# Two-layer language-model tower on one core: five waits change place, and the loop over the sequences is written out

## The chip, the core and the metric

The kernel runs on one core of a Trainium2 chip. The metric is the time of one execution of the whole program on the device, in microseconds (us), the lower the better; times given for a kernel are medians of several executions. Engines are named as in the profile: PE (matrix products and transposes), PEld (its weight loads), DVE, ACT, POOL and SP; a name with a q, such as SPq, is that engine's sequencer, which issues DMAs and handles semaphores.

## What is computed

Four sequences of 512 tokens (model width 256, float32) go through two layers. The reference, cut to its steps:

```
h = embed(x)                      # 4 tables by token range, rows projected to 256
h = h + delta_attn(layernorm(h))  # short convolutions, delta rule in chunks, two FIR filters
                                  # (5 and 64 taps), gate MLP, output projection
h = h + peer(layernorm(h))        # product keys: two top-16 over 64 keys per head, top-16 of the
                                  # pairs, gelu(xn.down) * softmax, sum over the up rows
h = h + ssm(layernorm(h))         # scan 0.9*h + 0.1*b, gates, output projection
h = h + moe(layernorm(h))         # 2 shared experts, 15 routed experts, 3 taken per token
```

## The kernel before, in words

Each engine has its own program; semaphores order them. The program has a **head** for the first sequence (embedding, projections, convolutions, 64-tap filter; `first_head_*`), then four **rounds**, one for each sequence, and then a **routed stage** that runs all tokens through the routed experts in 38 tiles of 256 rows (`routed_*`).

A round runs attention (`attn_*`, from L894), product-key memory (`peer_*`, from L1313), the state-space layer (`ssm_*`, from L1640) and the shared experts with the routing (`moe_*`, from L1736). The first three rounds also carry, in the pauses of their own work, the head of the next sequence (`ahead` is true). They are the three turns of a hardware loop (`Fori`, L2189, L2201, L2216, L2229, L2245), the first with b = 0; the fourth round is written out behind the loop. In order of time a round is bracketed by a handshake:

- `finish_sequence` (L2116): DVE adds 1 to `iter_done` when its round is done and waits for `go_on`. PE, ACT and POOL wait for that first count, add theirs and wait for `go_on` too.
- `sequence_sync` (L2130): SP waits for the first count, stores the hidden rows to DRAM (L2136), and then calls `clear_round` (L2121). It waits for all four counts and resets, one by one, every semaphore of the list `names` that was not reset within the round (L2126): 114 after the head, 53 after each round. Only then comes `go_on` (L2127 resets `iter_done` just ahead of it).
- Behind `go_on`, POOL first sends the marks of the finished sequence (`scatter_marks`, L1903 to L1910: 12 indirect DMAs to `marks_d`, waited for) and then starts on the masked products of the new attention (L1306). In the same place the other engines begin: PE with the Gram products (L903), ACT with their copies (L1080), DVE with the token ids of the next sequence (`ids_vector`, L525, which waits for a small DMA, L523) and then the first masks (L1148, L1149). PE transposes these (L913), ACT copies them (L1084), and the first level of products (L926) needs all four copies and POOL's mask.

Other places that the change touches:

- `norm_vector` (L598) and `norm_scalar` (L617): DVE forms the variances (L601 to L604), ACT takes the root (L619), DVE the reciprocal (L606) and the normalised rows (L614).
- `sim_and_down` (L1313) is the order by hand in which PE and ACT interleave four kinds of work: `sim` n (scores, two for each of four token tiles, L1539 and L1508), `down` n (32 products with a table, L1559 and L1519), `turn` (transposes of the next sequence's normalised rows) and `qkv` n. `norm_scalar(act, 1)` stands at the beginning of ACT's part of `turn`.
- In `peer_vector` (L1333) DVE selects the top 16 of each head, one token tile after another (`t` = 0 to 3, L1350 to L1364). At t = 1 it first adds the next sequence's embedding (L585), takes its moments (L596) and runs the whole `norm_vector`, with its wait for ACT.
- `moe_vector` (L1819): DVE computes the slots (L1868) and marks (L1872), waits for the bias product and adds it to the hidden rows (L1876), then runs taps 46 to 63 of the 64-tap filter of the next sequence (`long_taps`, L817: 18 operations of L829 and one of L832), and then adds the shared experts' results (L1887, 8 times) as PE makes them (L1762).
- `moe_gpsimd` (L1893): POOL scatters the token rows to `rows_d` (12 indirect DMAs, L1898) and waits until they have landed.

Of the kernel before, what the change touches and what calls it, by code (L numbers as in the profile page):

```python
# [17 lines left out]
BATCH, T = 4, 512  # L18
# [88 lines left out]
def build(nc, ins, out):  # L107
    ctx = ExitStack()
    with ctx:
# [110 lines left out]
        marked, marks_begun = sem("marked"), sem("marks_begun")  # L220
# [12 lines left out]

        attn_names = names[names.index("gram_ps"):names.index("sim_ps")]
        peer_names = [n for n in names[names.index("sim_ps"):names.index("xz_ps")] if n not in ("up_ps", "shared_in")]
        first_ids, first_step, first_rows, first_embedded = (
# [361 lines left out]
        def norm_vector(dve, v, use, src, rms=False):  # L598
            v.settle()
# [4 lines left out]
            nc.vector.tensor_scalar(ln_ve[:, 0, :], ln_mv[:, :, 1], 1e-5, None, ALU.add).then_inc(S["ln_var"], 1)  # L604
            dve.wait_ge(S["ln_std"], use + 1)
# [535 lines left out]
        def attn_vector(dve, v, b, ahead):  # L1141
            V = nc.vector
            if ahead:
                ids_vector(dve, v, S["ids_in"], S["rows_ready"])

            for t in range(NT):
                dve.wait_ge(S["gram_ready"], 2 * (t // 2) + 2)
                v.link(V.tensor_tensor(U_m[:, t], M_T[:, t], spread(level_mask[:, 0, :], 1, H), ALU.mult))  # L1148
                V.tensor_tensor(U_m[:, t], spread(ident[:, :], 1, H), U_m[:, t], ALU.subtract).then_inc(S["u0_ready"], 1)  # L1149

# [162 lines left out]
        def sim_and_down(ahead):  # L1313
# [7 lines left out]
            if ahead:  # L1321
                yield "turn", 0
            yield from (("sim", n) for n in (6, 7))
            yield from (("down", n) for n in range(12, 16))
            for n in range(6):
                yield from (("down", 16 + 2 * n + k) for k in range(2))
# [4 lines left out]
            yield from (("down", n) for n in range(28, XC))  # L1331

        def peer_vector(dve, v, b, ahead):  # L1333
# [8 lines left out]
            for t in range(NT):  # L1342
                if t == 1 and ahead:
                    embed_vector(dve, v, S["embedded"], 0)
                    dve.wait_ge(S["turn_ps"], 2 * KD)
                    norm_vector(dve, v, 1, emb)
# [154 lines left out]
        def peer_scalar(act, ahead):  # L1501
            turn_scalar(act, xT, 1, 0, 1)
            for kind, n in sim_and_down(ahead):
# [6 lines left out]
                elif kind == "embed":  # L1510
                    embed_scalar(act, S["embedded"], 0)
                elif kind == "turn":
                    norm_scalar(act, 1)
# [305 lines left out]
        def moe_vector(dve, v, b, ahead):  # L1819
# [52 lines left out]
            V.tensor_copy(marks[:, :, :, 0].bitcast(F32), gate3).then_inc(S["marks_ready"], 1)  # L1872
            for half in range(2):
# [5 lines left out]
            if ahead:  # L1879
                long_taps(dve, v, TAP_CHUNKS[2], TAP_CHUNKS[3])  # L1880
# [438 lines left out]
```

## Time and profile before

| what | value |
|---|---|
| median of 3 executions | 2648.63 us (2646.74 to 2654.69) |
| the profiled execution, its own time | 2648.92 us |
| its span in the trace | 2646.8 us |
| mean granted clock of PE | 0.829 of full speed |
| busy: PE, DVE, ACT, POOL | 76%, 66%, 20%, 15% |
| rounds, from one `go_on` to the next | 142.5 to 696.6, 1256.1, 1818.2 and 2327.8 us |
| routed stage | 2327.8 to 2646.8 us |

Times inside the program are counted from the start of the span. The profiled execution takes 2.1 us more than its span, and 0.3 us more than the median of the three. Busy shares are averages over stages with different limits. In a row of the timeline the first number is the start, the second the duration of the group (of all its instructions where it ends in x16), and the bracket behind it is the idle time of the engine just before it and what ended that.

### The profile page before, as it was taken

How to read it: one execution, taken by the hardware profiler on the slowest of the kernel's cores; microseconds unless marked ns; L12 is line 12 of the kernel's file. 1: busy time of each engine (PE TensorE's matmuls, PEld its weight loads, DVE VectorE, ACT ScalarE, POOL GpSimd, SP SyncE). 2: the span in 40 equal slices, each digit the busy share in tenths (PEclk: the TensorE clock that was granted, in tenths of full speed). 3: DMA queues.
4: the chain of work that ended last, by engine and by line, in shares of the span. 5: the costliest groups of instructions: out<-in, count | busy, mean ns of one | idle time of the engine just before them, and what ended most of it. 6: DMA issues, size and time to landing. Idle time of an engine off the chain costs nothing. (4 is left out here: it accounts for less than half of the span.)

```text
span 2646.8 us, 36918 instructions
## 1 busy us (share of the span) xinstructions
PE 2009.4 (76%) x13224; PEld 1498.2 (57%) x13224; DVE 1752.8 (66%) x5806; ACT 532.1 (20%) x947; POOL 400.1 (15%) x336
## 2 busy tenths in 40 slices
PE   5678682899695764997886828995959179869997
PEld 3676331767592333865853317675924067458886
DVE  2875679996484699984746899864848995322221
ACT  1222231022122220031222310321223001212221
POOL 2033000001340000001530000013300000134443
PEclk9588786897797885988887958977979679789998
DMA  7301011022000101040010110220001010068886
GB/s 183 62 1 20 8 44 38 32 65 56 10 9 11 28 28 65 2 96 33 2 19 12 44 64 2 64 56 9 1 8 48 8 65 33 22 148 214 215 216 157
DMA packets 158520, 145.44 MB, mean 55 GB/s; under 512 B 102238, under 2 KB 133698, under 8 KB 156242
## 3 DMA queue, kind: packets, MB, share of 16 engines
q1 hardware_dynamic: 114514, 74.24, 10.8%
q10 hardware_dynamic: 26752, 49.89, 6.2%
q0 software_dynamic: 17088, 19.10, 4.6%
q8 instruction: 102, 1.67, 0.3%
q14 instruction: 64, 0.52, 0.1%
HBM read 120.84 MB, written 24.46 MB: 55 GB/s over the span
## 5 line engine op out<-in xcount | busy, mean ns | idle before, releaser
L1898 POOL DMA_INDIRECT rows_d<-xn,slot_u x48 | 46.7, 973 | 1635.1 <-DVE slot_u L1868 1621.6
L1585 PE MATMUL bank<-arena 128*128 128x256 f32 x1024 | 249.7, 394 | 0.0
L1559 PE MATMUL bank<-xT,arena 128*128 128x512 f32 x512 | 232.5, 608 | 16.9 <-ACT arena L1519 16.9
L1600 PE MATMUL bank<-arena 128*128 128x32 f16 x4096 | 157.3, 192 | 68.4 <-DVE arena L1478 68.4
L1585 PEld LDWEIGHTS bank<-arena 128*128 128x128 f32 x1024 | 192.0, 195 | 23.1
L1600 PEld LDWEIGHTS bank<-arena 128*128 128x128 f16 x4096 | 152.8, 118 | 86.6 <-DVE arena L1478 62.5
L2053 DVE TENSOR_SCALAR arena<-bank,arena 128x256 f32<-128x256 f32 x76 | 37.8, 539 | 217.4 <-PE bank L1995 217.4
L1559 PEld LDWEIGHTS bank<-xT,arena 128*128 128x128 f32 x512 | 99.4, 195 | 142.6 <-issue 137.7
L829 DVE SCALAR_TENSOR_TENSOR arena<-arena,long_w 128x512 f32<-128x512 f32 x248 | 165.4, 744 | 0.1
L1306 POOL TENSOR_TENSOR arena<-arena,level_mask 128x512 f32<-128x512 f32 x96 | 126.6, 1332 | 242.6 <-ACT arena L1080 122.4
L1475 DVE TENSOR_TENSOR arena<-arena,iota_x 128x2048 f16<-128x2048 f16 x128 | 155.8, 1217 | 0.0
L1568 PE MATMUL bank<-ident,arena 128*128 128x128 f32 x48 | 12.3, 428 | 183.2 <-DVE arena L1446 106.3
L2106 POOL DMA_INDIRECT sum_d<-arena x76 | 118.6, 1560 | 172.8 <-DMA sum_d<-arena 82.1
L1974 PE MATMUL bank<-arena 128*128 128x256 f32 x608 | 138.8, 382 | 0.0
L1995 PE MATMUL bank<-arena 128*128 128x256 f32 x608 | 137.5, 379 | 1.2 <-DVE arena L2053 1.2
L1995 PEld LDWEIGHTS bank<-arena 128*128 128x128 f32 x608 | 115.4, 190 | 17.2 <-issue 1.6
L926 PE MATMUL bank<-arena 128*128 128x128 f32 x768 | 104.3, 287 | 23.6 <-POOL arena L1306 22.9
L1974 PEld LDWEIGHTS bank<-arena 128*128 128x128 f32 x608 | 113.6, 192 | 14.1
L1568 PEld LDWEIGHTS bank<-ident,arena 128*128 128x128 f32 x48 | 9.1, 221 | 188.0 <-DVE arena L1446 107.9
L2018 ACT ACTIVATE arena<-bank,arena 128x256 f32<-128x256 f32 x152 | 63.7, 470 | 250.1 <-PE bank L1974 250.1
L926 PEld LDWEIGHTS bank<-arena 128*128 128x128 f32 x768 | 97.7, 203 | 25.2 <-POOL arena L1306 24.1
L1519 ACT ACTIVATE arena<-bank 128x512 f32<-128x512 f32 x128 | 76.1, 597 | 153.6 <-PE bank L1559 153.6
(359 smaller groups left out, 3900.9 us busy)
## 6 DMA issues: line engine op xcount, KB each, us to landing
arena<-in_W ACTq DMA_DIRECT2D x76, 512.0 KB, 4.3
arena<-in_fir_long SPq DMA_DIRECT2D x8, 2048.0 KB, 12.1
arena<-in_downT SPq DMA_DIRECT2D x64, 256.0 KB, 2.8
arena<-in_up SPq DMA_DIRECT2D x16, 1024.0 KB, 9.5
arena<-rows_d ACTq DMA_DIRECT2D x38, 256.0 KB, 3.7
arena<-in_W SPq DMA_DIRECT2D x8, 1024.0 KB, 7.8
rows_d<-arena SPq DMA_DIRECT2D x15, 256.0 KB, 3.9
arena<-in_wq SPq DMA_DIRECT2D x1, 2048.0 KB, 8.8
```

The source lines that it names most:

```text
L829: v.step(V.scalar_tensor_tensor(acc, x, w, acc, ALU.mult, ALU.add))
L926: last = nc.tensor.matmul(B[4 + t % 2][:, h * P:(h + 1) * P], L_T[:, t, h, :], T_m[:, t, h, :], start=True, stop=True)
L1306: nc.gpsimd.tensor_tensor(L_T[:, t], M_T[:, t], spread(level_mask[:, lv, :], 1, H), ALU.mult)\
L1475: v.step(V.tensor_tensor(hx, beside(entT_x[:, tt], P), spread(iota_x[:, :, :], 1, GROUPS), ALU.is_equal))
L1519: nc.scalar.activation(grid[:, n, :], B[n % 2][:, :], ACT.Gelu).then_inc(S["down_act"], 1)
L1559: last = nc.tensor.matmul(B[n % 2][:, :], tab_d[:, (n // 2) % 2, n % 2, k, :], xT[:, k, :], start=(k == 0), stop=(k == KD - 1))
L1585: last = nc.tensor.matmul(B[6 + t % 2][:, 0:D], grid[:, j, t * P:(t + 1) * P], tab_u[:, j, :], start=(j == 0), stop=(j == XC - 1))
L1600: last = nc.tensor.matmul(B[n % 4][:, t * YC:(t + 1) * YC], hx[:, t // SIDE, :, t % SIDE], hw[:, i, t // SIDE, :, t % SIDE], start=(i == 0 ...
L1974: last = nc.tensor.matmul(bank[:, (c % 2) * TILE:(c % 2 + 1) * TILE], r_w1[:, p, k, c * P:(c + 1) * P], r_xT[:, p, k, :], start=(k == 0), ...
L1995: last = nc.tensor.matmul(B[7][:, h * D:(h + 1) * D], r_h[:, p, k, h * P:(h + 1) * P], r_w2[:, p, k, :], start=(k == 0), stop=(k == FC - 1))
L2018: nc.scalar.activation(r_h[:, p, c, :], B[1 + 2 * p + c // 2][:, (c % 2) * TILE:(c % 2 + 1) * TILE], ACT.Gelu, bias=r_b1[:, p, c:c + 1]).t ...
L2106: nc.gpsimd.indirect_dma_start(sum_d, bass.IndirectOffsetOnAxis(ap=r_marks[:, p, h, 1:2], axis=0), r_y[:, p, h, :], None, compute_op=ALU.a ...
```

## The change

It does seven things. (1) `norm_vector` is split in two; in `peer_vector` the first half stays at t = 1, the second half (with the waits for `turn_ps` and for ACT's root) goes to t = 2. ACT's `norm_scalar(act, 1)` becomes an item `norm` of its own in the order by hand, at the place where `turn` stood; `turn` goes behind `sim` 6 and 7 and `down` 12 to 17. (2) In `moe_vector` taps 46 to 63 go ahead of the wait for the bias product. (3) POOL's 12 mark DMAs go into `moe_gpsimd`, right behind the issue of the 12 row DMAs; the waits for both kinds stand behind them, still within the round. (4) `ids_vector` goes behind the masks L1148 and L1149. (5) `clear_round` resets 11 semaphores; 42 others are reset by SP at the beginning of a round, behind the issue of the ids DMA. (6) After the head, too, `clear_round` resets only the 11. (7) The five loops over the first three sequences are Python loops, so each engine's program holds three copies of the body. No arithmetic changes.

```diff
+        head_names = names[names.index("toep_in0"):names.index("gram_ps")]
+        end_names = names[names.index("xz_ps"):names.index("slot_ready")] + ["up_ps", "shared_in"]
+        every_round = names[:names.index("toep_in0")] + names[names.index("slot_ready"):]
...
         def norm_vector(dve, v, use, src, rms=False):
+            norm_begin_vector(v)
+            norm_end_vector(dve, v, use, src, rms)
+
+        def norm_begin_vector(v):
             v.settle()
...
             nc.vector.tensor_scalar(ln_ve[:, 0, :], ln_mv[:, :, 1], 1e-5, None, ALU.add).then_inc(S["ln_var"], 1)
+
+        def norm_end_vector(dve, v, use, src, rms=False):
             dve.wait_ge(S["ln_std"], use + 1)
...
         def attn_vector(dve, v, b, ahead):
             V = nc.vector
-            if ahead:
-                ids_vector(dve, v, S["ids_in"], S["rows_ready"])
-
             for t in range(NT):
...
+            if ahead:
+                ids_vector(dve, v, S["ids_in"], S["rows_ready"])
...
             yield from (("down", n) for n in range(6, 12))
             if ahead:
+                yield "norm", 0
+            yield from (("sim", n) for n in (6, 7))
+            yield from (("down", n) for n in range(12, 18))
+            if ahead:
                 yield "turn", 0
-            yield from (("sim", n) for n in (6, 7))
-            yield from (("down", n) for n in range(12, 16))
             for n in range(6):
-                yield from (("down", 16 + 2 * n + k) for k in range(2))
+                yield from (("down", 18 + 2 * n + k) for k in range(2))
...
-            yield from (("down", n) for n in range(28, XC))
+            yield from (("down", n) for n in range(30, XC))
...
                 if t == 1 and ahead:
                     embed_vector(dve, v, S["embedded"], 0)
+                    norm_begin_vector(v)
+                if t == 2 and ahead:
                     dve.wait_ge(S["turn_ps"], 2 * KD)
-                    norm_vector(dve, v, 1, emb)
+                    norm_end_vector(dve, v, 1, emb)
...
             V.tensor_copy(marks[:, :, :, 0].bitcast(F32), gate3).then_inc(S["marks_ready"], 1)
+            if ahead:
+                long_taps(dve, v, TAP_CHUNKS[2], TAP_CHUNKS[3])
             for half in range(2):
...
             dve.wait_ge(S["hid_out"], 2)
-            if ahead:
-                long_taps(dve, v, TAP_CHUNKS[2], TAP_CHUNKS[3])
...
-            pool.wait_ge(scattered, (b + 1) * (16 * NT * TAKE))
             pool.wait_ge(S["marks_ready"], 2)
-
-        def scatter_marks(pool, b):
-
-            pool.sem_inc(marks_begun, 1)
             for t in range(NT):
                 for k in range(TAKE):
                     nc.gpsimd.indirect_dma_start(marks_d, bass.IndirectOffsetOnAxis(ap=slot_u[:, t, k:k + 1], axis=0),
                                                  marks[:, t, k], None).then_inc(marked, 16)
+            pool.wait_ge(scattered, (b + 1) * (16 * NT * TAKE))
             pool.wait_ge(marked, (b + 1) * (16 * NT * TAKE))
...
-            for n in names:
-                if n not in cleared:
-                    sp.sem_clear(S[n])
+            for n in every_round:
+                sp.sem_clear(S[n])
...
             if ahead:
                 attn_sync(sp, b)
+            for n in head_names + end_names:
+                sp.sem_clear(S[n])
             peer_sync(sp, ahead)
...
-            with sp.Fori(0, BATCH - 1) as b:
+            for b in range(BATCH - 1):
                 sequence_sync(sp, b, True)
```

The last edit stands in the same form for POOL, PE, ACT and DVE.

## Rows read from the trace of the kernel before

**Rows 1.** Waits by engine and releaser: us in total, times, longest.

```profile
PE bank L1568 <- DVE arena L1446: 106.3, 4, 26.6
DVE ln_r L606 <- ACT ln_sd L619: 54.5, 16, 14.7
POOL arena L1306 <- DMA marks_d<-marks,slot_u: 10.7, 3, 5.6
```

**Rows 2.** Timeline, first round: DVE and ACT around the root of the next sequence.

```profile
331.29 0.16 DVE L604 TENSOR_SCALAR ln_ve<-ln_mv 128x4 f32<-128x4 f32 x1
...
345.95 0.21 ACT L619 ACTIVATE ln_sd<-ln_ve 128x8 f32<-128x8 f32 x1
346.19 0.18 DVE L606 RECIPROCAL ln_r<-ln_sd 128x4 f32<-128x4 f32 x1 [14.74 <-ACT ln_sd L619]
```

**Rows 3.** Chain that ended last, fourth round: first tile of the selection, first step behind four.

```profile
1996.83 2.13 DVE arena L1350 x16
...
2052.57 2.04 DVE arena L1371 x8
```

**Rows 4.** Timeline, end of the first round: POOL, DVE and PE.

```profile
645.54 0.99 POOL L1898 DMA_INDIRECT rows_d<-xn,slot_u  x1 [404.62 <-DVE slot_u L1868]
...
664.74 0.69 DVE L1876 TENSOR_TENSOR hid<-hid,bank 128x512 f32<-128x512 f32 x1 [18.23 <-PE bank L1791]
...
666.33 12.01 DVE L829 SCALAR_TENSOR_TENSOR arena<-arena,long_w 128x512 f32<-128x512 f32 x18
...
666.34 5.41 PE L1762 MATMUL bank<-arena 128*128 128x256 f32 x16 [0.78 <-DVE hid L1876]
...
679.46 12.59 PE L1762 MATMUL bank<-arena 128*128 128x256 f32 x48 [7.71 <-DVE hid L1887]
...
692.09 0.42 DVE L1887 TENSOR_TENSOR hid<-bank,hid 128x256 f32<-128x256 f32 x1 [1.30 <-PE bank L1762]
```

**Rows 5.** Timeline, end of the fourth round and beginning of the routed stage.

```profile
2301.01 1.00 POOL L1898 DMA_INDIRECT rows_d<-xn,slot_u  x1 [405.25 <-DVE slot_u L1868]
...
2309.46 14.08 PE L1762 MATMUL bank<-arena 128*128 128x256 f32 x64 [0.78 <-DVE hid L1876]
...
2315.08 0.97 POOL L1898 DMA_INDIRECT rows_d<-xn,slot_u  x1 [0.30 <-issue]
...
2323.58 0.42 DVE L1887 TENSOR_TENSOR hid<-bank,hid 128x256 f32<-128x256 f32 x1 [1.30 <-PE bank L1762]
...
2327.88 0.15 DVE L1923 TENSOR_SCALAR arena<-count 128x15 f32<-128x15 f32 x1 [3.87 <-remote]
```

**Rows 6.** Line L2126 (min/median/max ns, first and last start us); PE's first work behind it.

```profile
L2126 SPq EVENT_SEMAPHORE_RANGE_CLEAR  x326: 25/25/49, 136.3 to 2327.7; - x163
...
142.78 5.01 PE L903 MATMUL bank<-arena 64*128 64x128 f32 x32 [18.89 <-SPq L2127]
```

**Rows 7.** Timeline of PE: its first work in rounds two, three and four.

```profile
700.59 5.10 PE L903 MATMUL bank<-arena 64*128 64x128 f32 x32 [8.54 <-issue]
...
1260.18 5.11 PE L903 MATMUL bank<-arena 64*128 64x128 f32 x32 [8.35 <-issue]
...
1818.44 5.13 PE L903 MATMUL bank<-arena 64*128 64x128 f32 x32 [4.51 <-SPq L2127]
```

**Rows 8.** Timeline of PE: first product of the first level, rounds one to four.

```profile
157.95 0.55 PE L926 MATMUL bank<-arena 128*128 128x128 f32 x1 [0.77 <-ACT arena L1084]
...
716.88 0.58 PE L926 MATMUL bank<-arena 128*128 128x128 f32 x1 [5.51 <-POOL arena L1306]
...
1275.68 0.58 PE L926 MATMUL bank<-arena 128*128 128x128 f32 x1 [5.13 <-POOL arena L1306]
...
1840.98 0.58 PE L926 MATMUL bank<-arena 128*128 128x128 f32 x1 [12.23 <-POOL arena L1306]
```

**Rows 9.** POOL's DMA issue beside DVE; DVE's L1159, beside POOL's masks or not.

```profile
706.64 1.02 POOL L1908 DMA_INDIRECT marks_d<-marks,slot_u  x1 [0.30 <-issue]
...
L1159 DVE SCALAR_TENSOR_TENSOR arena<-arena,short_w x24: 735/740/1798, 167.4 to 1858.1; 128x512 f32<-128x512 f32 x24
```

More of the change, by code:

```diff
@@ L219, in build @@
         scattered = sem("scattered")
-        marked, marks_begun = sem("marked"), sem("marks_begun")
+        marked = sem("marked")
         routed = sem("routed")
@@ L232, in build @@
         stored = sem("stored")
+        head_names = names[names.index("toep_in0"):names.index("gram_ps")]
         attn_names = names[names.index("gram_ps"):names.index("sim_ps")]
         peer_names = [n for n in names[names.index("sim_ps"):names.index("xz_ps")] if n not in ("up_ps", "shared_in")]
+        end_names = names[names.index("xz_ps"):names.index("slot_ready")] + ["up_ps", "shared_in"]
+        every_round = names[:names.index("toep_in0")] + names[names.index("slot_ready"):]
+        assert sorted(head_names + attn_names + peer_names + end_names + every_round) == sorted(names)
         first_ids, first_step, first_rows, first_embedded = (
@@ L1511, in peer_scalar @@
                     embed_scalar(act, S["embedded"], 0)
+                elif kind == "norm":
+                    norm_scalar(act, 1)
                 elif kind == "turn":
-                    norm_scalar(act, 1)
                     turn_scalar(act, xT_next, 2, 4, 5)
@@ L2119, in finish_sequence, with clear_round @@
             eng.wait_ge(go_on, round_no)
-        def clear_round(sp, cleared):
+        def clear_round(sp):
             sp.wait_ge(iter_done, 4)
-            for n in names:
-                if n not in cleared:
-                    sp.sem_clear(S[n])
+            for n in every_round:
+                sp.sem_clear(S[n])
             sp.sem_clear(iter_done)
@@ L2137, in sequence_sync @@
                 .then_inc(stored, 16)
-            clear_round(sp, attn_names + peer_names)
+            clear_round(sp)
         def sequence_gpsimd(pool, b, ahead):
@@ L2150, in sequence_gpsimd @@
             finish_sequence(pool, b + 2)
-            scatter_marks(pool, b)
         def sequence_tensor(pe, b, ahead):
@@ L2187, in _ @@
             sp.sem_inc(stored, 16)
-            clear_round(sp, [])
-            with sp.Fori(0, BATCH - 1) as b:
+            clear_round(sp)
+            for b in range(BATCH - 1):
                 sequence_sync(sp, b, True)
@@ L2200, in _ @@
             finish_sequence(pool, 1)
-            with pool.Fori(0, BATCH - 1) as b:
+            for b in range(BATCH - 1):
                 sequence_gpsimd(pool, b, True)
@@ L2215, in _ @@
             finish_sequence(pe, 1)
-            with pe.Fori(0, BATCH - 1) as b:
+            for b in range(BATCH - 1):
                 sequence_tensor(pe, b, True)
@@ L2228, in _ @@
             finish_sequence(act, 1)
-            with act.Fori(0, BATCH - 1) as b:
+            for b in range(BATCH - 1):
                 sequence_scalar(act, b, True)
@@ L2244, in _ @@
             finish_sequence(dve, 1)
-            with dve.Fori(0, BATCH - 1) as b:
+            for b in range(BATCH - 1):
                 sequence_vector(dve, b, True)
```

## The prediction

> **What bounds the kernel now.** I read the waits first, then the timeline around each place that the change touches, then the first work of PE behind each handshake. No engine is the bound of the whole: the end is set by one chain that passes from engine to engine, so a piece is worth what it takes out of that chain.
>
> In the peer stage DVE leads. PE stands idle up to 26.6 us in each round for DVE's last step ahead of the transposes, 106.3 us over four rounds [rows 1]; PE's own work there has that much slack. Within DVE's selection the reader sees one hole of 14.74 us: variances are ready at 331.45, but ACT takes the root only at 345.95, behind its place in the order by hand [rows 2]. Of the 54.5 us in 16 such waits [rows 1] the three rounds with a next sequence hold some 44.
>
> At the end of a round PE and DVE lead. DVE idles 18.23 us for the bias product, then runs 12.01 us of filter taps while PE, after 16 products, idles 7.71 us for DVE's additions [rows 4]. The fourth round has no taps, and there PE runs all 64 products in one piece [rows 5].
>
> Then comes the handshake, and behind it the masks, where POOL's marks lead in three of four rounds: PE's first level waits 5.51, 5.13 and 12.23 us for POOL, and 0.77 us for ACT in round one, which has no marks ahead of it [rows 8].
>
> **The change part by part.** The sum is made against the profiled execution, 2648.92 us, which is 0.3 us over the median of 2648.63.
>
> *Root of the next sequence (three rounds).* DVE goes on with tile 1 at 331.45. A tile takes (2052.57 - 1996.83) / 4 = 13.94 us [rows 3], so it is done at 345.39; the root is ready at 345.95 + 0.21 = 346.16 [rows 2], since ACT's item `norm` stands where it stood. DVE waits 0.77 us in place of 14.74: 13.97 saved, 41.9 in three rounds. The steps themselves stay on DVE. What is late next is nothing in PE or ACT: `turn` goes six `down` later in their order, but `sim` 6 and 7, which waited for tile 1, come 14 us earlier, and the slack of 26.6 us [rows 1] covers a misjudgement; without it, each us of PE would count. Bounds: 12 to 14.7 a round.
>
> *Taps ahead of the bias.* 12.01 us and one short operation go into a hole of 18.23 us [rows 4]: cost nothing, with 5 us left. Without that cover they would cost what stands over. PE then runs on: first 16 products as now, 666.34 + 5.41 = 671.75; 48 more at the fourth round's pace, 14.08 x 48/64 = 10.56 [rows 5], to 682.31; the last addition ends 0.46 behind PE, as there (2324.00 against 2323.54). New end 682.8 against 692.51 [rows 4]: 9.7, and 29.2 in three rounds. Upper end: if the first 16 ran at the fourth round's pace too (3.52 us), 11.6 a round, 34.8. Lower end: see POOL, next, and the second case.
>
> *Marks within the round.* POOL issues a DMA every (2315.08 - 2301.01) / 11 = 1.279 us [rows 5]; 24 of them take 23 x 1.279 + 0.97 = 30.4 us, from 645.54 to 675.9 [rows 4]. The wait for landing behind the last mark was 10.7 us in three cases, the longest 5.6, so 2.6 in the two others [rows 1]. POOL is ready at 678.5 to 681.5, ahead of DVE's 682.8: hidden by 1.3 to 4.3 us. In the fourth round it is not: 2301.01 + 30.4 = 2331.4, landed 2334.0 to 2337.0, where DVE ends at 2324.0 [rows 5]. This is a new wait on the path, and everything of the routed stage stands behind it. The handshake behind POOL costs 3.88 us as now (2324.00 to 2327.88) less 42 resets (below) less the store's issue, which is long past: 1.2. DVE's tables start at 2335.2 instead of 2327.88, a **loss of 7.3 us**, at most 10.3. That the marks then no longer share the queues with the first loads of the experts I take as nothing; it could give back 1 or 2.
>
> *Behind the handshake.* From PE's first Gram product to its first level it took 15.17, 16.29, 15.50 and 22.54 us in rounds one to four [rows 6, 7, 8]. Round one shows what is left without marks: 15.17, so 1.1 + 0.3 + 7.4 = 8.8 saved. That is less than POOL's lateness suggests, since POOL's four masks then run beside DVE's and both get slower. An uncontended start would be 22.54 - 12.23 = 10.3 plus the 0.77 to ACT, 11.1; as round one has the same collision, I take 15.17 and leave up to 4 a round for the range. The ids, now behind the masks, lie in DVE's idle time before the first level; they delayed nothing in round one, so they get zero of their own, but without this edit the next one would be eaten by their DMA.
>
> *Loop written out.* Entering rounds two and three, PE idles 8.54 and 8.35 us before its first product, put down to issue; entering round four, where there is no jump back, 4.51, put down to the handshake [rows 7]. 4.0 + 3.8 = 7.9 saved. Bounds: 0, if another engine needs its time too, to 7.9.
>
> *Fewer resets.* 114 resets run from 136.3 [rows 6] to 142.5 (table of the rounds): 0.054 us each. Bounds: 0.057, if all the time to PE's start at 142.78 is theirs, and 0.043, the difference to the 3.88 us of a handshake with 53, which holds the store's issue too. After the head 103 fall away, 5.6; after rounds one to three 42 each, 3 x 2.3 = 6.9 (5.4 to 7.2); the fourth's are in the loss above. The 42 moved resets, 2.3 us, are issued by SP in a round's beginning, behind the ids DMA, and SP's next duty is the first table load after attention, over 100 us later: nothing.
>
> **Sum:** 41.9 + 29.2 + 8.8 + 7.9 + 5.6 + 6.9 - 7.3 = 93.0. 2648.92 - 93.0 = **2555.9 us**, 3.5% less.
>
> **A rule against it.** Taps now run beside POOL's DMA issue. The nearest row: beside DVE's masks, which like the taps read two operands from SBUF, a mark took 1.02 us to issue in place of 0.97 [rows 9]; 12 such cost 0.6 us, inside the margin of 1.3. The Trainium skill, page "SBUF — State Buffer", section on who interferes with whom, says that a DVE instruction with two SBUF inputs contends with a GpSimd instruction that reads SBUF, and that the one issued second is blocked in full. If that held for the DMA issue, the sum would be that of the second case below, 2591 in place of 2555.9; the row speaks against it.
>
> **The rivals.**
> 1. *The forecast*, 2555.9.
> 2. *Taps and POOL's DMA issue block each other.* An operation of the taps' form took 0.740 us alone and up to 1.798 beside POOL's masks [rows 9], 2.43 times. The taps would take 12.01 x 2.43 = 29.2 us and, with the short operation, end at 676.4, 11.7 us after the bias is ready; three rounds lose 35: 2591. For it: the same form, the same two engines. Against: the marks beside the masks, 1.02. It begins to count when an operation takes over 18.23 / 19 = 0.96 us.
> 3. *The 4 us of the jump stay*, because the instructions of a new copy come late however they are reached, or ACT or DVE need them too: 2563.8. Against: PE enters round four, its own copy, without it [rows 7].
> 4. *Slower than before.* The stall of 4.0 us at a jump back is time in which PE has no instructions. If each engine's first pass through a new copy stalled now and then, a copy would have to lose (2648.9 - 2555.9) / 2 = 46 us, a dozen stalls of 4.0 us on the path, before the gain is gone. With twice that the time is 2742. For it: two new copies of a large body. Against: head, fourth round and first pass of the loop are all first passes, and the fourth took 509.6 us with no head to carry.
> 5. *The split does not do what it says*: DVE's second half meets a wait of the same length at t = 2, for instance for `turn_ps` or the root. Then 41.9 are gone: 2598. Against: both are ready by 346.2.
>
> **How the numbers follow.** Forecast 0.84, second case 0.07, third 0.04, slower 0.02, fifth 0.02, and 0.01 that several gains are eaten so that nothing is left. The predicted time is the forecast's. Its range: downwards 5.6 (tap rounds), 4 (part of the 12 of uncontended masks) and 2 (loads), and 1 or 2 of PE's clock; that is 2543. Upwards 3 (landing in the fourth round), 6 (root at 12), 4 (POOL late by 1 or 2 a round); 2569, which holds the third case. That leaves out the second, fourth and fifth, 0.11, and some tail. A measurement of this kernel can tell about 0.3%, 8 us, from no change. Faster by more than that: cases 1, 2, 3, 5, 0.97; same 0.01; slower 0.02.
>
> **What would show it.** In the profile after: DVE's wait at L606 of about 0.8 us, with tile 1's selection ahead of it; 64 products of the shared experts in one piece in all rounds, with DVE's 18.2 us hole filled by 18 taps of 0.67 us each; POOL's masks starting with DVE's, with no wait on marks; PE's idle time at every round's entry down to about 2.3 us; and DVE's first table step some 11 us behind its last addition. Taps above 0.96 us would make case 2 right, a PE idle of 6 us at an entry case 3, and holes put down to issue within rounds two and three case 4. The prediction is wrong if the handshakes after rounds one to three wait for POOL by more than 2 us each, or if PE's wait for DVE ahead of the transposes has shrunk to nothing.

## The result, and the profile after

The changed kernel takes **2536.39 us** (median of 4 runs, 2535.52 to 2541.54), where the kernel before takes 2651.66 (4 runs, 2646.74 to 2654.79): ratio 0.9571, 95% interval 0.9548 to 0.9593, so 4.3% less. Forecast were 2555.9 us and a range of 2543 to 2569. The sign was right and the mechanisms were too, but two terms of the sum took stretches of PE's work as fixed that were not, and the time lies below the range.

The profiled execution took 2535.52 us; its span is 2533.2, against 2646.8 before: 113.6 us less, where the sum had 93.0. The views that answer to those of before follow. The inserted code moves the line numbers: L1363 is the selection's L1350 of before, L616 its L606, L839 its L829, L1776 its L1762, L913 its L903, L1315 its L1306. First the waits (us in total, times, longest):

```profile
PE bank L1582 <- DVE arena L1459: 106.4, 4, 26.6
...
POOL arena L1315 <- ACT arena L1090: 137.2, 4, 112.6
```

PE's wait ahead of the transposes is what it was [rows 1], so DVE leads there as before. POOL's masks now wait for ACT, in all four rounds; no wait on marks is left in front of them.

Timeline of the first round around the root, DVE and ACT (start us, us, engine, line, operation; idle time before it and what ended it):

```profile
321.68 0.17 DVE L612 TENSOR_SCALAR ln_ve<-ln_mv 128x4 f32<-128x4 f32 x1
321.76 2.12 DVE L1363 MAX8 arena<-arena 128x8 f32<-128x64 f32 x16
...
336.38 0.21 ACT L629 ACTIVATE ln_sd<-ln_ve 128x8 f32<-128x8 f32 x1
...
336.69 0.18 DVE L616 RECIPROCAL ln_r<-ln_sd 128x4 f32<-128x4 f32 x1 [0.94 <-ACT ln_sd L629]
```

The hole of 14.74 us [rows 2] is 0.94: DVE takes the next tile at 321.76, directly behind the variances, and comes back to the root 15 us later.

Timeline of the end of the first round, POOL, DVE and PE:

```profile
623.66 0.99 POOL L1912 DMA_INDIRECT rows_d<-xn,slot_u  x1 [392.46 <-DVE slot_u L1882]
...
624.40 12.01 DVE L839 SCALAR_TENSOR_TENSOR arena<-arena,long_w 128x512 f32<-128x512 f32 x18
...
627.62 1.02 POOL L1912 DMA_INDIRECT rows_d<-xn,slot_u  x1 [0.30 <-issue]
...
642.75 0.69 DVE L1892 TENSOR_TENSOR hid<-hid,bank 128x512 f32<-128x512 f32 x1 [5.62 <-PE bank L1805]
...
644.36 14.08 PE L1776 MATMUL bank<-arena 128*128 128x256 f32 x64 [0.78 <-DVE hid L1892]
...
653.56 0.97 POOL L1917 DMA_INDIRECT marks_d<-marks,slot_u  x1 [0.30 <-issue]
...
658.48 0.42 DVE L1901 TENSOR_TENSOR hid<-bank,hid 128x256 f32<-128x256 f32 x1 [1.30 <-PE bank L1776]
...
660.11 2.82 PE L913 MATMUL bank<-arena 64*128 64x128 f32 x32 [1.67 <-SPq L2136]
```

The 18 taps fill DVE's wait for the bias, at the same 12.01 us as before [rows 4], and 5.62 us of that wait are left. PE runs its 64 products in one piece. POOL issues its last mark at 653.56 and is done with it at 654.53, four microseconds ahead of the end of DVE's last addition at 658.90. PE's idle time at the entry is 1.67 us where it was 8.54 [rows 7], and its 32 Gram products take 2.82 us where they took 5.10. That last figure is one that the forecast did not have.

The end of the fourth round, DVE and POOL, in the timeline:

```profile
2204.92 0.42 DVE L1901 TENSOR_TENSOR hid<-bank,hid 128x256 f32<-128x256 f32 x1 [1.30 <-PE bank L1776]
...
2211.69 0.96 POOL L1917 DMA_INDIRECT marks_d<-marks,slot_u  x1 [0.30 <-issue]
...
2216.60 0.15 DVE L1933 TENSOR_SCALAR arena<-count 128x15 f32<-128x15 f32 x1 [11.25 <-issue]
```

From DVE's last addition (2205.34) to the first table step 11.26 us pass, where it was 3.88 [rows 5]: POOL's last mark is issued 6 us late, and must land.

**Where the 113.6 us are.** Both traces were cut at the same events of each round:

| stretch | before, us | after, us | saved | forecast |
|---|---|---|---|---|
| DVE's selection, rounds 1 to 3 | 75.49 each | 61.65 each | 41.5 | 41.9 |
| router to slots, and bias to last addition, rounds 1 to 3 | 41.9, 42.0, 44.4 | 31.7 each | 33.1 | 29.2 |
| last addition to PE's first Gram product, rounds 1 to 3 | 8.08, 7.89, 4.05 | 1.20, 1.20, 1.66 | 16.0 | 14.8 |
| first Gram product to first level, rounds 1 to 4 | 15.2, 16.3, 15.5, 22.5 | 15.2, 13.8, 13.8, 13.8 | 12.9 | 8.8 |
| head, to PE's first Gram product | 142.8 | 132.9 | 9.9 | 5.6 |
| last handshake | 3.88 | 11.26 | -7.4 | -7.3 |
| fourth round, transposes ahead of the state-space layer to the slots | 64.7 | 61.4 | 3.3 | 0 |
| routed stage | 318.9 | 316.6 | 2.3 | 0 |
| all the rest | | | 2.0 | 0 |

The forecast is right to 1.2 us in root, entries and last handshake. The surplus sits in the end of a round (3.9), in the way to the first level (4.1), in the head (4.3) and in parts that the change does not touch (7.6: fourth round, routed stage and the rest). A second profile of the changed kernel (run `a_after` below, span 2537.8 us) tells what repeats. It saves 41.5, 33.1, 16.4, 12.9 and 10.0 us in the first five rows, but nothing in the fourth round's row, and it loses 0.5 in "all the rest". Its surplus over the forecast is 16.0 us where the first profile has 20.6; the other 4.6 are scatter, and so luck.

The granted clock shows the surplus of the first two. Windows of PE, after: us, PE busy (instructions), granted clock, DMA share, GB/s; they are the FIR's matmuls, the 64 products and the Gram products of the table's first round.

```profile
622.21:632.80 10.59, 10.59 (x130) 0.68 0.19 76
644.36:658.44 14.08, 14.08 (x64) 1.00 0.03 2
660.11:662.93 2.82, 2.82 (x32) 1.00 0.49 166
```

The same work in the kernel before; here the 64 products come as 16 and 48.

```profile
644.09:653.60 9.51, 9.51 (x130) 0.78 0.20 77
666.34:671.75 5.41, 5.41 (x16) 0.68 0.00 0
679.46:692.05 12.59, 12.59 (x48) 0.84 0.01 1
700.59:705.69 5.10, 5.10 (x32) 0.50 0.05 4
```

Before, PE was granted 0.50 of its clock, the lower level (1.2 GHz), all through the Gram products; after, 1.00 (2.4 GHz), and the same 32 take 2.82 us. The 64 products gain too, 18.00 us to 14.08, and the FIR's matmuls ahead of them pay 1.08 of it back: the lower level has moved there. So the clock is not only given back, its lower stretch also moves between neighbouring pieces of work, and one product group alone misleads.

### The profile page after: what moved, and what is told of

Its sections match the earlier page's. It is cut to its first block, busy times and chain, and to the rows that moved or that the text cites. A ratio compares the mean times of both kernels' runs of the same rounds, so it can differ in the third digit from the quotient of the medians.

```text
span 2533.2 us, 36736 instructions
## 1 busy us (share of the span) xinstructions
PE 1969.8 (78%) x13224; PEld 1479.9 (58%) x13224; DVE 1764.2 (70%) x5806; ACT 526.4 (21%) x943; POOL 407.2 (16%) x336
## 4 chain that ended last, share of the span: by engine, by line
PE 34%; DVE 15%; issue 1%; POOL 1%; ACT 1%; DMA 1%; ACTq 0%; POOLq 0%; SPq 0%; DVEq 0%
PE bank L1984 5%; PE bank L2005 5%; PE bank L1599 5%; PE bank L1614 2%; PE bank L936 2%; PE bank L1082 2%; PE bank L1079 1%; PE bank L1672 1%; PE bank L1766 1%; DVE arena L1488 1%; PE bank L1050 1%; DVE arena L1428 1%; PE bank L1573 1%; DVE arena L1366 1%; DVE arena L1369 1%
## 5 line engine op out<-in xcount | busy, mean ns | idle before, releaser
L1573 PE MATMUL bank<-xT,arena 128*128 128x512 f32 x512 | 226.2, 594 | 3.0 <-ACT arena L641 2.3
L1599 PEld LDWEIGHTS bank<-arena 128*128 128x128 f32 x1024 | 192.3, 195 | 22.9
L1315 POOL TENSOR_TENSOR arena<-arena,level_mask 128x512 f32<-128x512 f32 x96 | 132.8, 1395 | 269.4 <-ACT arena L1090 137.2
L839 DVE SCALAR_TENSOR_TENSOR arena<-arena,long_w 128x512 f32<-128x512 f32 x248 | 165.4, 746 | 0.0
L1488 DVE TENSOR_TENSOR arena<-arena,iota_x 128x2048 f16<-128x2048 f16 x128 | 156.2, 1220 | 0.0
L2005 PEld LDWEIGHTS bank<-arena 128*128 128x128 f32 x608 | 115.7, 190 | 17.0 <-issue 1.6
L1984 PEld LDWEIGHTS bank<-arena 128*128 128x128 f32 x608 | 114.4, 193 | 14.1
L767 PEld LDWEIGHTS bank<-arena 128*64 128x64 f32 x1024 | 96.9, 203 | 14.0 <-DMA arena<-in_fir_long 7.2
```

The source lines that it names most:

```text
L767: last = nc.tensor.matmul(B[6][0:64, c * 8:(c + 1) * 8], toep[:, c, :], win[:, :, 64 * q + c], start=True, stop=True)
L839: v.step(V.scalar_tensor_tensor(acc, x, w, acc, ALU.mult, ALU.add))
L1315: nc.gpsimd.tensor_tensor(L_T[:, t], M_T[:, t], spread(level_mask[:, lv, :], 1, H), ALU.mult)\
L1488: v.step(V.tensor_tensor(hx, beside(entT_x[:, tt], P), spread(iota_x[:, :, :], 1, GROUPS), ALU.is_equal))
L1573: last = nc.tensor.matmul(B[n % 2][:, :], tab_d[:, (n // 2) % 2, n % 2, k, :], xT[:, k, :], start=(k == 0), stop=(k == KD - 1))
L1599: last = nc.tensor.matmul(B[6 + t % 2][:, 0:D], grid[:, j, t * P:(t + 1) * P], tab_u[:, j, :], start=(j == 0), stop=(j == XC - 1))
```

## The experiments

Two accounts are set against each other. **F**: durations are fixed, as in the forecast, and the surplus is luck or some cost that was counted too low. **C**: the mechanisms are the forecast's, but shorter pauses of PE also leave it the upper clock level, so that the pieces shrink. Kernels are the changed one with one part undone, if nothing else is said; "more" and "less" are then against its 2536.39 us. Three groups ran on three chips: root, taps, marks and loop undone on the first, resets, loop with ids and taps alone on the second, the last four kernels on the third. The kernel before measured 2645.93, 2644.1 and 2651.8 us there, so a time is compared with one of another group only roughly, to some us; the stretches in the traces are the firmer ground. The two accounts are named "Theory C" and "Rival F" in the expectations.

**Root undone.** The norm is one step again and waits at t = 1, and `norm_scalar` and `turn` stand where they stood before.

```diff
-                    norm_begin_vector(v)
-                if t == 2 and ahead:
                     dve.wait_ge(S["turn_ps"], 2 * KD)
-                    norm_end_vector(dve, v, 1, emb)
+                    norm_vector(dve, v, 1, emb)
```

> The changed kernel with edit (1) undone (the root of the next sequence waited for at t = 1, 'turn' where it was). Both theories, fixed durations and a clock that follows PE's pauses: DVE waits 14.7 us again in three rounds and DVE leads there, so 41 to 42 us more than the changed kernel's 2536.4: about 2578. If the edit had gained by PE's order and not by DVE's wait, much less: under 2560.

Measured 2576.73 us (2575.81 to 2577.84; ratio to before 0.9738, 0.9715 to 0.976), 40.3 more. Timeline, DVE:

```profile
338.52 0.18 DVE L616 RECIPROCAL ln_r<-ln_sd 128x4 f32<-128x4 f32 x1 [14.75 <-ACT ln_sd L629]
```

The hole is back to 0.01 us, and the selection takes 75.49 us again: the root is worth what was forecast. (The run undoes DVE's split and the order of PE and ACT together. It does not part them, but the trace has the whole loss inside DVE's selection.) This kernel also shows the clock moving. The same pieces, windows of PE:

```profile
636.45:645.90 9.45, 9.45 (x130) 0.78 0.18 71
658.71:674.48 15.77, 15.77 (x64) 0.89 0.03 2
```

The FIR's matmuls are 1.1 us faster than in the changed kernel and the 64 products 1.7 slower, with the same instructions in the same order; only what went before differs. Router to slots and bias to end together take 32.0 against 31.7 us.

**Taps undone.** The 18 taps stand behind the bias again.

```diff
-            if ahead:
-                long_taps(dve, v, TAP_CHUNKS[2], TAP_CHUNKS[3])
             for half in range(2):
...
             dve.wait_ge(S["hid_out"], 2)
+            if ahead:
+                long_taps(dve, v, TAP_CHUNKS[2], TAP_CHUNKS[3])
```

> The changed kernel with the taps behind the bias again. Theory C (the rest of the gain over the forecast is TensorE's clock, which stays at its upper level where PE no longer pauses): a round's end goes back from 16.15 us to about 27.8, 11.6 to 12.7 us a round, 35 to 37 in all: about 2572. Rival F (durations fixed as forecast): 9.7 a round, 29.2: about 2565.6.

Measured 2577.40 us (2575.70 to 2579.47; ratio 0.9738, 0.9715 to 0.9761): 41.0 more, above both accounts and nearer to C. Timeline of PE:

```profile
644.86 3.72 PE L1776 MATMUL bank<-arena 128*128 128x256 f32 x16 [0.78 <-DVE hid L1890]
...
657.97 13.69 PE L1776 MATMUL bank<-arena 128*128 128x256 f32 x48 [9.39 <-DVE hid L1901]
```

Here the first 16 products run at the upper level (3.72 us, not 5.41), PE then idles 9.39 us for the taps, and the 48 behind the pause take 13.69 at a granted clock of 0.77. Bias to last addition is 28.87 us in all three rounds, against 16.15: 12.7 a round, 38.2 together. The Gram products show more of C:

```profile
673.32 4.20 PE L913 MATMUL bank<-arena 64*128 64x128 f32 x32 [1.67 <-SPq L2136]
```

They come after the same short idle time as in the changed kernel, and take 4.20 us, not 2.82, at a granted clock of 0.63; 0.4 us a round of that reach the first level. Of the profiled spans' difference of 44.5 us, 2.7 lie in one stretch of the fourth round, the state-space layer with the transposes ahead of it, at 47.1 in place of 44.4 us. Eight of the fourteen profiles of this case have 47.1 there and six 44.4, and the changed kernel shows both; the 8 products with `w_C` take 7.19 us at a granted clock of 0.50 in the ones and 3.88 at 0.94 in the others. So that is not the taps'.

**Taps alone.** The kernel before, with this edit and no other.

```diff
+            if ahead:
+                long_taps(dve, v, TAP_CHUNKS[2], TAP_CHUNKS[3])
             for half in range(2):
...
             dve.wait_ge(S["hid_out"], 2)
-            if ahead:
-                long_taps(dve, v, TAP_CHUNKS[2], TAP_CHUNKS[3])
```

> The kernel before with the taps alone moved ahead of the bias. Theory C: the 64 products run in one piece at full clock, 11.6 to 12.7 us a round, 35 to 37 less than before; the Gram products behind the long handshake stay slow. Rival F: 9.7 a round, 29.2 less.

Measured 2610.51 us (2609.48 to 2610.72; ratio 0.9873, 0.985 to 0.9895), 33.6 less than the 2644.1 of the kernel before on this chip, between the two accounts. Bias to end: 17.83, 17.83 and 16.14 us, of which the first is

```profile
662.84 15.77 PE L1762 MATMUL bank<-arena 128*128 128x256 f32 x64 [0.78 <-DVE hid L1878]
```

With the 17.83 of two rounds the step is worth what was forecast (27.77 - 17.83 = 9.9), with 28.85 - 16.14 = 12.7 in the third. So the taps have two prices, and which one a round pays goes with where the lower level lay before it. Behind the taps' round end the Gram products of round four are faster too, though PE idles 4.51 us before them as it did before [rows 7]:

```profile
1781.78 4.40 PE L903 MATMUL bank<-arena 64*128 64x128 f32 x32 [4.51 <-SPq L2127]
```

The kernel before has 5.13 us for them, at a granted clock of 0.50; here it is 0.61. Equal idle time does not make equal clocks.

**The kernel before, once more**, for the spread of these stretches.

> The kernel before once more, for its head. If the head's 4 us are the luck of the first loads, PE's first qkv product lies anywhere from 49 to 54 us here; if they come with the edits, it lies at 53.6 as in the first trace, and at 48.9 in every run of the changed kernel with the loop written out.

One run, 2652.89 us. Bias to end is 28.85 us in all three rounds, where the first profile had 27.77, 27.78 and 28.85; router to slots 15.6 in all, where it had 14.17, 14.17 and 15.56. The first product of the first projection starts at 51.01 us, not at 53.64. The prices taken from the first round were thus those of one of two patterns, and the head's start in the first profile was a late one.

**Marks undone.** POOL issues the 12 marks behind the handshake again.

```diff
+            pool.wait_ge(scattered, (b + 1) * (16 * NT * TAKE))
             pool.wait_ge(S["marks_ready"], 2)
+
+        def scatter_marks(pool, b):
+
...
-            pool.wait_ge(scattered, (b + 1) * (16 * NT * TAKE))
             pool.wait_ge(marked, (b + 1) * (16 * NT * TAKE))
...
             finish_sequence(pool, b + 2)
+            scatter_marks(pool, b)
```

> The changed kernel with POOL's marks behind the handshake again, also in the last round. Rival F: 8.8 us lost at the masks, 7.3 won at the last handshake: +1.5, about 2538. Theory C: the masks' stage is now 13.8 us from the Gram products at full clock, and with marks ahead of POOL's masks it is 20 to 23, so 18 to 27 us lost and 7.4 won: +11 to +20, about 2550.

Measured 2547.90 us (2547.35 to 2548.26; ratio 0.9628, 0.9606 to 0.9651): 11.5 more, within C's 11 to 20, where F had 1.5. Timeline of PE, second round:

```profile
662.48 2.82 PE L913 MATMUL bank<-arena 64*128 64x128 f32 x32 [1.66 <-SPq L2139]
...
681.90 3.78 PE L936 MATMUL bank<-arena 128*128 128x128 f32 x16 [10.40 <-POOL arena L1315]
```

The first level waits 10.40 us for POOL's masks, more than the 5.51 of before [rows 8], because everything ahead of it has become faster and the marks have not. The way from the Gram products to it takes 19.4, 18.6 and 20.5 us in place of 13.8: 17.1 lost. At the end 10.1 are won back, since the last handshake takes 1.17. That makes 7.0; most of the rest of the 11.5 lies in the attention behind the first level, up to the selection, with 156.4 to 158.3 us a round where the changed kernel has 155.8 to 158.4 in its two profiles. Whether the marks have a part in that is open.

**Loop undone.** The `Fori` loops over the first three sequences are back.

```diff
-            for b in range(BATCH - 1):
+            with pe.Fori(0, BATCH - 1) as b:
```

> The changed kernel with the hardware loop put back. Rival F: 3.9 us at each of two jumps back, 7.9: about 2544.3. Theory C: these 4 us of pause bring the clock down for the Gram products (4.8 us in place of 2.6), so the masks' stage grows by 1.4 at each as well, 10.7 in all: about 2547. If the head was 4 us shorter because the program is written out, it is long again here: PE's first qkv product near 53.6 us in place of 48.9, and the time 4 us more.

**Loop undone, and the ids ahead of the masks**, as before.

```diff
         def attn_vector(dve, v, b, ahead):
+            if ahead:
+                ids_vector(dve, v, S["ids_in"], S["rows_ready"])
...
-            if ahead:
-                ids_vector(dve, v, S["ids_in"], S["rows_ready"])
```

> The changed kernel with the hardware loop put back and the token ids ahead of the masks again; to be held against the run with the loop alone, 2551.1. If the ids are on the path once marks and resets are gone, their DMA (2.9 us) and steps hold the first mask up behind the Gram copies in all three rounds: 0.5 to 4 us each, 2552.5 to 2563. If they hide behind the Gram products and copies, as in round one of the kernel before: within 1 us of 2551.1.

Measured 2551.07 us (2549.56 to 2552.08; ratio 0.9641, 0.9618 to 0.9663) and 2549.51 (2548.44 to 2550.78; 0.9641, 0.9618 to 0.9663). The first is 14.7 more than the changed kernel, 4 above what C had and 7 above F. Timeline of PE with the loop, second round:

```profile
666.59 5.10 PE L913 MATMUL bank<-arena 64*128 64x128 f32 x32 [5.60 <-issue]
```

PE's first product comes 5.14 and 5.60 us behind the last addition in rounds two and three, and 1.60 in round four, its own copy: 4 us for each jump back, as forecast. But behind these 5 us of pause the Gram products take 5.10 us again, and the first level comes 15.1 instead of 13.8 us after the first of them. The entries lose 8.3 us by the loop (7.9 forecast), and the clock another 2.6. The head takes 2.8 us longer, with PE's first projection at 51.62 us and not at 48.87, half the way to the 53.6 of the expectation. Another 2.6 lie in the attention, which scatters by as much between profiles of one kernel. The ids add 0.1 us a round (15.18 against 15.09): that edit is worth nothing by itself, as forecast. Ids ahead of the masks without the loop was not run.

**Resets undone.** SP resets all of a round's semaphores within the handshake again, in the head's too.

```diff
-            for n in every_round:
-                sp.sem_clear(S[n])
+            for n in names:
+                if n not in cleared:
+                    sp.sem_clear(S[n])
```

> The changed kernel with all resets back in the handshake (114 after the head, 53 after each round). Rival F: 5.6 + 3 x 2.3 + 2.3 for the last = 14.8: about 2551. Theory C: PE's pause of 1.2 us becomes 3.5; if that is long enough for the clock to fall, the Gram products take 4.8 us in place of 2.6 and the masks' stage 15.2 in place of 13.8 in three rounds, 4 more: about 2555.

Measured 2556.37 us (2555.11 to 2558.65; ratio 0.9669, 0.9647 to 0.9692): 20.0 more, F had 2551 and C 2555. Timeline of PE:

```profile
669.61 4.41 PE L913 MATMUL bank<-arena 64*128 64x128 f32 x32 [4.43 <-SPq L2137]
```

The head's handshake ends 5.6 us later (forecast 5.6), the next two 2.75 (2.3), the third and the last 2.2 each, and the Gram products take 4.41 us at a granted clock of 0.61, which puts the first level back by 0.7 us in three rounds. Three kernels with the same end of a round now stand in order: 1.67 us of idle time and 2.82 us for the 32 products, 4.43 and 4.41, 5.60 and 5.10; the taps alone, with 4.51 and 4.40 in round four, stand beside the second. Two with another end of a round lie off it: the undone taps, with 1.67 and 4.20, and the kernel before in its fourth round, with 4.51 and 5.13 [rows 7]. So the pause just ahead is not all that counts; the work before it counts too.

**What bounds the rest.** Two costs of the changed kernel were open: POOL's lateness at the end, and POOL's masks beside DVE's. The next four kernels ran on one chip, five times each. The first is the changed kernel itself, and the three others are held against it.

> The changed kernel itself on this chip, as the measure for the three beside it: 2536 to 2541. PE's first qkv product between 48 and 50 us if the head's luck of the loads is like in five runs so far of the changed kernel without the loop.

Measured 2538.31 us (2537.89 to 2539.84; ratio 0.9583, 0.9563 to 0.9604). PE's first projection starts at 49.03 us, as expected.

**The last round's marks behind the handshake**, the others as changed.

```diff
-            pool.wait_ge(S["marks_ready"], 2)
+            if ahead:
+                pool.wait_ge(S["marks_ready"], 2)
+                scatter_marks(pool)
...
             finish_sequence(pool, b + 2)
+            if not ahead:
+                scatter_marks(pool)
+                pool.wait_ge(marked, (b + 1) * (16 * NT * TAKE))
```

> The changed kernel, with the last round's marks alone behind the handshake again. Loss theory of the prediction (POOL's 24 DMAs hold the last handshake back by 7.3 us, and the whole routed stage behind it): 7 to 7.5 us less than the changed kernel beside it. Rival (the marks beside the experts' first loads cost as much as they cost in the handshake): 0 to 3 us less.

Measured 2530.27 us (2528.38 to 2531.99; ratio 0.9554, 0.9533 to 0.9574), 8.0 less. Timeline, DVE and POOL:

```profile
2209.50 0.15 DVE L1941 TENSOR_SCALAR arena<-count 128x15 f32<-128x15 f32 x1 [1.17 <-issue]
...
2209.72 0.97 POOL L1927 DMA_INDIRECT marks_d<-marks,slot_u  x1 [9.30 <-SPq L2144]
```

DVE's tables start 1.2 us behind the last addition, and the marks run beside them. In the profiles the last handshake is 9.5 us shorter (1.17 against 10.71), about the forecast's loss of 7.3 before the 2.3 that it counted as won by fewer resets are set against it. The routed stage takes 316.8 us, as with the marks ahead of it (316.5): the loads of the experts do not suffer from them. The forecast's loss at this place was real and could be avoided.

**POOL's masks behind DVE's.** POOL waits for all four of DVE's masks.

```diff
+            pool.wait_ge(S["u0_ready"], NT)
```

> The changed kernel, with POOL's masks waiting until DVE has made its own. Collision theory (DVE's and POOL's operations with two operands in SBUF exclude each other, 1.75 us in place of 0.69, and DVE's set the first level): first level 10 us behind the Gram products in place of 13.8, about 4 us a round, 14 to 16 us less in four rounds. Rival (POOL's masks are needed as early as they are): its first mask ends later and the first level waits for it, same or up to 3 us a round slower.

Measured 2524.27 us (2523.16 to 2525.15; ratio 0.953, 0.951 to 0.9551), 14.0 less. Timeline of the changed kernel, then of this one, second round:

```profile
662.54 0.69 DVE L1155 TENSOR_TENSOR arena<-arena,level_mask 128x512 f32<-128x512 f32 x1 [3.64 <-ACT arena L1090]
662.59 6.78 POOL L1315 TENSOR_TENSOR arena<-arena,level_mask 128x512 f32<-128x512 f32 x4 [8.06 <-ACT arena L1090]
663.27 1.63 DVE L1156 TENSOR_TENSOR arena<-ident,arena 128x512 f32<-128x512 f32 x1
664.82 1.75 DVE L1155 TENSOR_TENSOR arena<-arena,level_mask 128x512 f32<-128x512 f32 x1
...
673.91 1.41 PE L936 MATMUL bank<-arena 128*128 128x128 f32 x5 [0.77 <-ACT arena L1094]
```

```profile
657.20 0.69 DVE L1156 TENSOR_TENSOR arena<-ident,arena 128x512 f32<-128x512 f32 x1
657.81 0.68 DVE L1155 TENSOR_TENSOR arena<-arena,level_mask 128x512 f32<-128x512 f32 x1
...
662.02 7.42 POOL L1316 TENSOR_TENSOR arena<-arena,level_mask 128x512 f32<-128x512 f32 x6 [13.55 <-DVE arena L1156]
663.82 1.41 PE L936 MATMUL bank<-arena 128*128 128x128 f32 x5 [0.77 <-ACT arena L1094]
```

Beside POOL's masks four of DVE's eight operations take 1.63 to 1.75 us; alone, each takes 0.69. With the one wait added none of them is slow, and the first level comes 9.8 us behind the start of the Gram products, not 13.8. In round one, where these products run at the lower level in both kernels, it is 11.2 in place of 15.2; the forecast had put this start at 11.1 and kept it for the range only. The traces thus save 16.1 us here, of which some 0.6 a round are lost again in the attention of rounds two to four. The Trainium skill, page "SBUF — State Buffer", section "Who interferes with whom", says that a DVE instruction with two SBUF inputs contends with a GpSimd instruction that reads SBUF, and calls the port pair that they share an exclusive lock. For POOL's tensor operations the trace agrees: an operation of DVE takes 1.75 where it takes 0.69 alone, and POOL's four take 1.70 each, where they take 1.27 in the kernel with the wait.

**Both together.**

> Both edits together, at two places of the chain that do not touch: the sum of the two gains, 21 to 23 us less than the changed kernel beside it if both theories hold.

Measured 2515.24 us (2512.93 to 2517.11; ratio 0.9496, 0.9475 to 0.9517), 23.1 less than the changed kernel beside it; 8.0 and 14.0 make 22.0, so the two add up. This version is faster than both kernels of the case.

## Why the prediction was right in its parts and wrong in its sum

1. **Root**: right. 41.9 forecast, 41.5 in the traces, 40.3 with the step undone. DVE's wait is 0.94 us, not 0.77, and PE's wait ahead of the transposes did not move, so the slack that the forecast leaned on was there.
2. **Taps**: hidden, as said; 5.62 us of cover stood over (5 forecast). What failed is the step "first 16 products as now", which took the price of the first round, 5.41 us at a granted clock of 0.68, for a fixed one, and its 27.77 us for all three rounds. From router to slots and from bias to end together all three take 31.7 us now. In rounds one and two that is 10.2 us less, with 1.4 us of what the products gained paid ahead of the slots. In round three, where the kernel before took 44.4 us and not 41.9, it is 12.7: 3.0 of the 3.9 us of surplus are that round's. The forecast's upper end, 34.8, was near the 33.1 found.
3. **Marks**: in rounds one to three POOL's last mark was issued four microseconds ahead of DVE's end (1.3 to 4.3 forecast, with the landing), and the handshakes do not wait for POOL. In the fourth they come late by what was said: 7.4 us against 7.3.
4. **Behind the handshake**: this is the second step that failed, "I take 15.17". Round one shows the masks' collision together with Gram products at the lower level (5.0 us for the 32), and the number was used for rounds whose pause had gone. It is 13.8 in these, with 2.82 us for the 32: 4.1 us in sum. Undone loop and undone resets bring back 15.1 and 14.5, with the pause.
5. **Loop and resets**: right, with 16.0 against 14.8 in the entries and 5.6 for the head's resets. Their price in the clock was missing, 2.6 and 2.1 us with each undone.
6. **Head and parts not touched**: the remaining 4 us of the head come from PE's first projection starting at 48.87 instead of 53.64 us. Eight other profiles of written-out versions have it between 48.15 and 50.68, those with the loop at 51.62 and 49.87, the kernel before at 53.64 and 51.01, and at 49.77 with the taps alone. That is scatter in part. But the two kinds differ in what comes last ahead of the embedding's product, for which ACT has to copy its transposes. ACT's last step on the constants ends at 33.7 to 34.6 us in all nine written-out profiles and at 35.6 to 39.5 in all five with the loop:

```profile
40.00 3.78 PE L577 MATMUL bank<-proj,arena 84*128 84x256 f32 x8 [4.83 <-ACT arena L572]
```

```profile
35.22 3.78 PE L581 MATMUL bank<-proj,arena 84*128 84x256 f32 x8 [0.67 <-ACT arena L576]
```

By the medians of both kinds, 48.9 and 51.0, some 2 us go with the loop; by what way is open, and the forecast had no term for it. The 3.3 us of the fourth round are the clock again, and luck: the changed kernel had 44.4 us in one profile and 47.1 in another for the state-space layer. The 2.3 of the routed stage lie within what its versions show (315.3 to 319).

The sum was therefore too careful by about 4 us each for the clock in two places and for the head, and by 7.6 in parts taken as unchanged, nearly all with one sign. The range had "1 or 2 of PE's clock"; about half of the 20.6 us is clock, in pieces of 1 to 4, and 3.3 of it is luck. Beside its own kernel before the changed one is 115.3 us faster (2651.66) and 113.5 on the third chip; the 2644.1 and 2645.93 of the other two chips are some 6 us lower. So the forecast missed by more than the scatter, but a part of the 20.6 us is scatter.

**The rivals.** The second fell: 18 taps beside POOL's DMA issue took 12.01 us, and an issue 1.01 to 1.09 in place of 0.97. (The forecast's row of 1.02 was not the worst of its kind: the mark just before it, beside DVE's first masks, took 1.31.) What the Trainium skill says in the section named above holds for the masks, where both engines do arithmetic on SBUF; a block in full is not what these issues show, and no run here tells whether an issue is a read of SBUF in the sense of that page. The third fell: PE's entries idle 1.67, 1.66 and 2.12 us, and the jump is worth 4 us each with the loop put back. The fourth fell: the table's stretches of rounds one to three agree within 0.15 us with each other, but for the first round's Gram products (1.4) and one entry (0.5), and their attention within 0.2 us (156.2 to 156.4), so no copy stalls. The fifth fell: DVE meets 0.94 us at t = 2.

## What to carry to other kernels

A wait ahead of PE's work has two prices, its own length and the clock at which PE comes back; look up the granted clock of the stretch behind each pause before you call its duration fixed, and take a stretch from all rounds and, if there is one, a second profile. A step that moves into the handshake is free only in the rounds that have something to hide it: treat the last one separately (8.0 us here). And where POOL and DVE each do two-operand work at the same time, let the one that nobody waits for stand back; one wait won 14.0 us here.

## What the runs showed of the hardware

- The same 32 matmuls took 2.82, 4.41 or 5.10 us at a granted clock of 1.00, 0.61 and 0.50, behind 1.67, 4.43 and 5.60 us of idle time. With other work ahead of the pause they took 4.20 us behind 1.67, and 4.40 or 5.13 behind 4.51.
- The place of the lower level is not fixed by the program: the kernel before had bias to end at 27.77 us in some rounds and 28.85 in others, with 14.2 and 15.6 us from router to slots ahead of it, and the changed kernel had 3.88 and 7.19 us for the same 8 products of its fourth round in two profiles.
- Issuing an indirect DMA on POOL and a two-input DVE operation hardly disturb each other (mostly 1.02 against 0.97 us for the issue, once 1.31; the taps 12.01 us with and without), two tensor operations do (1.75 against 0.69).
- A jump back of the loop held up PE for about 4 us each time (5.14 and 5.60 us from the last addition to PE's next product, 1.20 without).
- A semaphore reset on SP costs 0.054 us by the head's 103 of them (5.55 us), 0.065 by the 42 of a round (2.75 us).
